# Strassen's identity on the gate and up products of a transformer layer, with weight sums on VectorE

**Profile.** How to read it: one execution, slowest core, us unless ns; L and a number is a source line. 1 busy time by engine, 2 the same in 40 slices (tenths; PEclk the granted TensorE clock), 3 DMA queues, 4 the chain that set the end, 5 groups by cost and what they waited for, 6 DMA issues and landing times.

```text
span 5154.9 us, 68481 instructions; the slowest of 8 cores (5139.8 to 5154.9 us)
## 1 busy us (share of the span) xinstructions
PE 4849.9 (94%) x24000; PEld 2296.2 (45%) x24000; DVE 1460.7 (28%) x2132; ACT 1299.2 (25%) x2435; POOL 777.5 (15%) x1258
## 2 busy tenths in 40 slices
PE   5788888898899898998999999999999999999999
PEld 1345444555345444443444444444444444444444
DVE  5744554455433555333000010001100000000000
ACT  4344445544401555655000000000000000000000
POOL 4411111111101333332000000000000000000000
PEclk8899999999999999999999999999999999999999
DMA  6312122212443555111445545456544444445554
GB/s 177 74 30 38 30 42 38 38 30 38 97 115 83 147 144 146 35 35 30 75 75 75 75 75 75 75 123 131 121 91 74 74 75 75 75 75 88 114 119 90
DMA packets 159250, 414.18 MB, mean 80 GB/s; under 512 B 17804, under 2 KB 34828, under 8 KB 158280
## 3 DMA queue, kind: packets, MB, share of 16 engines
q0 software_dynamic: 74896, 269.06, 32.9%
q1 hardware_dynamic: 83736, 138.65, 8.0%
q10 hardware_dynamic: 288, 2.10, 0.1%
HBM read 619.95 MB, written 58.81 MB: 132 GB/s over the span
## 4 chain that ended last, share of the span: by engine, by line
PE 83%; DVE 8%; issue 4%; ACT 2%; DMA 1%; POOL 1%; DVEq 0%; ACTq 0%; POOLq 0%; SPq 0%
PE ps L753 34%; PE ps L773 17%; PE ps L693 8%; PE ps L588 5%; PE ps L613 4%; PE ps L596 4%; PE ps L704 2%; PE ps L718 2%; PE ps L640 2%; PE ps L643 2%; DVE xf L979 1%; PE ps L623 1%; DVE ps L993 1%; DVE tr L990 1%; DVE tr L989 1%
## 5 line engine op out<-in xcount | busy, mean ns | idle before, releaser
L753 PE MATMUL ps<-hh,w 128*128 128x512 bf16 x8192 | 1808.9, 379 | 1.3 <-ACT sgt L934 1.3
L753 PEld LDWEIGHTS ps<-hh,w 128*128 128x128 bf16 x8192 | 801.4, 98 | 968.3 <-issue 2.2
L773 PE MATMUL ps<-gu,w 128*128 128x512 bf16 x4096 | 884.4, 379 | 0.0
L934 ACT ACTIVATE sgt<-ps 128x512 f32<-128x512 f32 x256 | 152.9, 597 | 2123.8 <-PE ps L760 2118.0
L1193 DVE TENSOR_TENSOR gu<-sgt,ps 128x512 bf16<-128x512 f32 x256 | 176.0, 688 | 1648.2 <-ACT sgt L934 1648.2
L773 PEld LDWEIGHTS ps<-gu,w 128*128 128x128 bf16 x4096 | 400.8, 98 | 483.3
L588 PE MATMUL ps<-xn,w 128*128 128x512 bf16 x2048 | 572.7, 388 | 40.6 <-POOL xn L1231 34.4
L693 PE MATMUL ps<-xn,w 128*128 128x512 bf16 x2048 | 601.7, 383 | 0.0
L898 ACT ACTIVATE pt<-ps,negb 128x512 bf16<-128x512 f32 (+3 forms) x640 | 383.5, 624 | 289.1 <-PE ps L704 286.7
L832 ACT ACTIVATE z<-ps 128x512 f32<-128x512 f32 (+3 forms) x640 | 336.5, 532 | 415.6 <-PE ps L623 337.5
L588 PEld LDWEIGHTS ps<-xn,w 128*128 128x128 bf16 x2048 | 199.0, 100 | 253.6 <-issue 68.3
(11 more groups left out here) (126 smaller groups left out, 3311.9 us busy)
## 6 DMA issues: line engine op xcount, KB each, us to landing
w<-wint POOLq DMA_DIRECT2D x128, 512.0 KB, 6.3
w<-wupt POOLq DMA_DIRECT2D x128, 512.0 KB, 6.7
w<-wdnt POOLq DMA_DIRECT2D x128, 512.0 KB, 6.5
xf<-xt SPq DMA_DIRECT2D x16, 1024.0 KB, 15.9
base_sp<-xt SPq DMA_DIRECT2D x64, 256.0 KB, 2.4
rx<-xt SPq DMA_DIRECT2D x64, 256.0 KB, 3.4
rb<-base_sp SPq DMA_DIRECT2D x64, 256.0 KB, 3.9
base_sp<-rb SPq DMA_DIRECT2D x64, 256.0 KB, 3.4
```

Of the source, the lines that this page charges most:

```text
L753: m = e.matmul(ps[b][:], w[:, jc * 128:(jc + 1) * 128], H2[jc][:, blk(i)], start=jc == 0, stop=kind == "up" and jc == NJ - 1)
L773: m = e.matmul(ps[b][:], w[:, f * 128:(f + 1) * 128], GU[fc][:, blk(i)], start=fc == 0, stop=fc == NFC - 1)
```

**Timings so far.**

- median of 3 runs: 5158.67 us (5158.26 to 5159.95)
- profiled execution, its own time: 5156.44 us
- its span, slowest core: 5154.9 us
- TensorE busy (share of the span): 4849.9 us (94%)
- VectorE busy: 1460.7 us (28%)
- ScalarE busy: 1299.2 us (25%)
- chain that ended last, by engine: PE 83%, DVE 8%, issue 4%, ACT 2%
- moved by DMA: 414.18 MB, mean 80 GB/s

**Task.**

```
xn  = layernorm(x)
x   = x + attn1(xn) + ffn(xn)          # attn1: 16 heads, rope, scores**4, causal, divided by their sum
# ffn, D = 2048, F = 8192, rank 16:
attn = softmax attention of rmsnorm(xn) (16 causal heads)
mod  = 0.1 * tanh(attn @ A)            # A: D x 16
h    = rmsnorm(xn)
gate = silu(h @ W_in.T + mod * (h @ A) @ B)
up   = h @ W_up.T
ffn  = xn + (gate * up) @ W_down.T
```

**Change tried.** Two feature chunks and the two token blocks of a half form one job, a 2x2 block product: weight blocks A11, A12, A21, A22 (two chunks by two halves of the 2048 inputs, 1024 columns each) against blocks B of the normalized rows. Strassen's identity gives it with seven products of 8 matmuls, where the plain form takes eight. Five weight sums or differences per job are made by VectorE while the job before runs; the combinations of the rows are made once per half, as the rows are normalized. Three products are copied out of PSUM by ScalarE, and VectorE combines them with the banks to the four blocks. The four rank-16 matmuls of a gate job read operands of 32 partitions, at partitions 0, 32, 64 and 96, and stand one after the other. The features are split in two (`ch`): after each half of the features the down product adds 32 chunks, so each output block is loaded, added to and stored twice per token half. Weights pass through three slots of 1 MB, one job each.

```diff
+def ffn_jobs():
+    for hf in range(2):
+        for ch in range(2):
+            for p in range(16):
+                yield "gate", hf, ch, p
+                yield "up", hf, ch, p
             for ic in range(16):
...
+                yield "down", hf, ch, ic
...
+        SUM = [[at(f"s{n}{i}", 1024, BF16, O_XN + (24 + 6 * i + 2 * j) * KB) for j, n in enumerate("abc")]
+               for i in range(2)]
+        GU = [at(f"gu{i}", 1024, BF16, O_XN + (36 + 2 * i) * KB) for i in range(32)]
...
+        R = [at(f"r{i}", 4096, BF16, O_W + 8 * i * KB) for i in range(NR)]
+        B11, B22, HA, HC = [at(f"h{n}", 4096, BF16, O_A + 8 * i * KB) for i, n in enumerate(("11", "22", "a", "c"))]
+        SN = [{n: at(f"sn{n}{i}", 512, F32, O_B + (6 * i + 2 * j) * KB) for j, n in enumerate("431")}
+              for i in range(2)]
...
+            def lin(hf):
                 for i in range(2):
...
+                    p = ps[LIN[hf][i]]
+                    if hf:
+                        pe.wait_ge(S["ob"], 32 * 2 - 2)
+                    else:
+                        pe.wait_ge(S["nr"], 128)
+                        pe.wait_ge(S["ev2"], ALL2)
                     pe.wait_ge(S["at"], 16)
...
+                    pe.wait_ge(S["h2"], H2_OPS[hf])
+                    parts = ((0, B11), (8, HC), (8, B11)) if i == 0 else ((0, HB), (0, B22), (8, B22))
+                    for r, (a0, blk8) in enumerate(parts):
+                        for j in range(8):
+                            m = e.matmul(p[:], AT[:, (a0 + j) * 16:(a0 + j) * 16 + 128], cols(blk8, j),
+                                         start=r == 0 and j == 0, stop=r == 2 and j == 7)
                     m.then_inc(S["lin"], 1)
...
+            def product(bank, lhs, rhs, first):
+                for j in range(8):
+                    m = e.matmul(ps[bank][:], lhs[:, j * 128:(j + 1) * 128], cols(rhs, j),
+                                 start=first and j == 0, stop=j == 7, skip_group_check=not first)
+                return m
+            def pair(n, job):
+                k = PAIR_NO[n]
+                kind, hf, ch, p = job
+                bk = banks(job)
+                r, (sa, sb, sc) = R[n % NR], SUM[k % 2]
+                if k >= 2:
+                    pe.wait_ge(S["fv"], 6 * (k - 1))
+                    if kind == "gate":
+                        pe.wait_ge(S["sg"], 4 * (k // 2))
+                    else:
+                        pe.wait_ge(S["gu"], 4 * (k // 2))
+                    if p == 0:
+                        pe.wait_ge(S["ob"], 32 * (2 * hf + ch) - (4 if kind == "gate" else 0))
+                elif k == 0:
+                    pe.wait_ge(S["ex"], NTL)
+                    pe.wait_ge(S["mod"], mod_no(H - 1, 3))
+                else:
+                    pe.wait_ge(S["m2"], 2)
+                pe.wait_ge(S[f"fw{n % NR}"], raw_done(n))
+                product(bk["21"], r[:, 3072:4096], HC, True).then_inc(S["fp"], 1)
+                product(bk["12"], r[:, 0:1024], HB, True).then_inc(S["fp"], 1)
+                pe.wait_ge(S["fs"], 5 * k + 1)
+                product(bk["11"], sa, HA, True).then_inc(S["fp"], 1)
+                pe.wait_ge(S["fs"], 5 * k + 2)
+                pe.wait_ge(S["sn"], 3 * k + 1)
+                product(bk["21"], sb, B11, False).then_inc(S["fp"], 1)
+                pe.wait_ge(S["fs"], 5 * k + 3)
+                pe.wait_ge(S["sn"], 3 * k + 2)
+                m = product(bk["12"], sc, B22, False)
+                if kind == "gate":
+                    g = 8 * ch + p // 2
+                    pe.wait_ge(S["sn"], 3 * k + 3)
+                    pe.wait_ge(S["m2"], 6 * hf + 6)
+                    pe.wait_ge(S[f"bb{g % 2}"], 16 * (8 * hf + g // 2 + 1))
+                    for q, c in enumerate(("11", "21", "12", "22")):
+                        f = (2 * (p % 2) + (c[0] == "2")) * 128
+                        m = e.matmul(ps[bk[c]][:], BB[g % 2][32 * q:32 * q + 32, f:f + 128],
+                                     M2[32 * q:32 * q + 32, :], start=c == "22", stop=True, skip_group_check=c != "22")
+                m.then_inc(S["fp"], 1)
+                pe.wait_ge(S["fs"], 5 * k + 4)
+                pe.wait_ge(S["sn"], 3 * k + 3)
+                product(bk["11"], r[:, 1024:2048], HE, False).then_inc(S["fp"], 1)
+                pe.wait_ge(S["fs"], 5 * k + 5)
+                product(bk["22"], r[:, 2048:3072], HD, kind == "up").then_inc(S["fp"], 1)
+            def down(n, job):
+                kind, hf, ch, ic = job
+                part = 2 * hf + ch
+                pe.wait_ge(S[f"fw{n % NR}"], raw_done(n))
+                for i in range(2):
+                    b = (2 * ic + i) % 8
+                    if ic == 0:
+                        pe.wait_ge(S["fv"], 6 * (32 * part + 31))
+                        pe.wait_ge(S["sg"], 64 * (part + 1))
+                    elif ic < 4:
+                        pe.wait_ge(S["gu"], 64 * (part + 1))
+                        pe.wait_ge(S["fv"], 6 * (32 * part + 32))
+                    else:
+                        pe.wait_ge(S["ob"], 2 * (DOWN_NO[n] - 4) + i + 1)
+                    for f in range(32):
+                        pe.wait_ge(S["gu"], 64 * part + 4 * (f // 2) + 4)
+                        m = e.matmul(ps[b][:], R[n % NR][:, f * 128:(f + 1) * 128], GU[f][:, blk(i)],
+                                     start=f == 0, stop=f == 31)
+                    m.then_inc(S["dn"], 1)
+            for n, job in enumerate(JOBS):
+                if job[0] == "gate" and job[2:] == (0, 0):
+                    lin(job[1])
+                if job[0] == "down":
+                    down(n, job)
+                else:
+                    pair(n, job)
...
+            def snap(k, which, bank):
+                act.wait_ge(S["fp"], 7 * k + "431".index(which) + 1)
+                e.activation(out=SN[k % 2][which][:], in_=ps[bank][:], func=AF.Copy).then_inc(S["sn"], 1)
+            def silu(dst, src):
+                e.activation(out=dst, in_=src, func=AF.Silu).then_inc(S["sg"], 1)
+            act.wait_ge(S["h2"], H2_OPS[0])
+            act.wait_ge(S["sv2"], NTL)
+            for n, job in enumerate(JOBS):
+                if job[0] == "down":
+                    continue
+                k, bk = PAIR_NO[n], banks(job)
+                if k >= 2:
+                    act.wait_ge(S["fv"], 6 * (k - 1))
+                    if job[0] == "up":
+                        act.wait_ge(S["gu"], 4 * (k // 2))
+                if job == ("gate", 1, 0, 0):
+                    act.wait_ge(S["h2"], H2_OPS[1])
+                snap(k, "4", bk["21"])
+                snap(k, "3", bk["12"])
+                snap(k, "1", bk["11"])
+                if job[0] == "gate":
+                    act.wait_ge(S["gu"], 4 * (k // 2))
+                    act.wait_ge(S["fv"], 6 * k + 2)
+                    silu(SG["12"][:], ps[bk["12"]][:])
+                    act.wait_ge(S["fv"], 6 * k + 3)
+                    silu(SG["21"][:], ps[bk["21"]][:])
+                    act.wait_ge(S["fv"], 6 * k + 4)
+                    silu(SG["11"][:], SG["11"][:])
+                    act.wait_ge(S["fv"], 6 * k + 6)
+                    silu(SG["22"][:], SG["22"][:])
...
+            def piece(kind, j, hf, src, sem, done):
                 dve.wait_ge(S["ln2"], 16)
...
+                dve.wait_ge(sem, done)
+                for i in range(2):
+                    dve.wait_ge(S[f"rh{i}"], 16 * (hf + 1))
+                if kind == "b11":
+                    scaled(cols(B11, j), src[:], j, hf, 0)
+                elif kind == "b22":
+                    scaled(cols(B22, j), src[:], 8 + j, hf, 1)
+                    mixed(cols(HA, j), cols(B11, j), cols(B22, j), ALU.add)
+                elif kind == "b12":
+                    scaled(src[:], src[:], j, hf, 1)
+                    mixed(cols(HB, j), src[:], cols(B22, j), ALU.subtract)
+                    mixed(cols(HD, j), src[:], cols(B11, j), ALU.add)
                 else:
...
+                    scaled(src[:], src[:], 8 + j, hf, 0)
+                    if "c" in kind:
+                        mixed(cols(HC, j), src[:], cols(B11, j), ALU.subtract)
+                    if "e" in kind:
+                        mixed(cols(HE, j), src[:], cols(B22, j), ALU.add)
+            def sums(n):
+                k = PAIR_NO[n]
+                r, (sa, sb, sc) = R[n % NR], SUM[k % 2]
+                a11, a12, a21, a22 = [r[:, 1024 * q:1024 * (q + 1)] for q in range(4)]
+                dve.wait_ge(S[f"fw{n % NR}"], raw_done(n))
+                dve.wait_ge(S["fp"], 7 * (k - 1))
+                e.tensor_tensor(out=sa[:], in0=a11, in1=a22, op=ALU.add).then_inc(S["fs"], 1)
+                e.tensor_tensor(out=sb[:], in0=a21, in1=a22, op=ALU.add).then_inc(S["fs"], 1)
+                e.tensor_tensor(out=sc[:], in0=a11, in1=a12, op=ALU.add).then_inc(S["fs"], 1)
+                e.tensor_tensor(out=a12, in0=a12, in1=a22, op=ALU.subtract).then_inc(S["fs"], 1)
```

(243 more changed lines are left out.)

175 lines of the change are left out of this document (45 added, 130 removed), and 3 rows, old and new, of the table SEMS.

**Effect.** Run time went down by 4.4%.

The changed kernel takes 4925.13, 4927.13 and 4951.89 us in three runs, and 4924.85 us in one more that is not in the median; the kernel before takes 5158.47 us (median of four). The ratio is 0.9562, 95% interval 0.953 to 0.9593.

The account below looks back on a forecast made before the run. TensorE was taken to set the time. From the kernel before, 220.8 us fewer for products, 6.9 more for projections and 41.4 fewer for bundles gave 4903 us; about 12 us of new waits made 4915, range 4890 to 4970.

Parts of the forecast that it names:

- Main cause: Gate and up jobs: seven products instead of eight, 1024 fewer TensorE matmuls at 0.2156 us each, 220.8 us less.
- the longer projections: Projections feeding the rank-16 term: 48 matmuls instead of 32 per half, 6.9 us more.
- The bundle term: Gate jobs: 256 rank-16 matmuls become 64 bundles of four; one slot per bundle saves 41.4 us, four slots nothing.
- New waits: Start of the two halves and turns to the down product: about 12 us of added waiting.
- VectorE hides: Gate and up pair: VectorE's 22.7 us fit beside 24.4 us of TensorE, so the added work should just hide.
- The way to the other side: Gate and up: 26 dependent VectorE operations wait 0.2 us each, pair 28.5 us, about 5170 us; chance of slower 0.06.

Follow-up runs that it names:

- run 4952: Third run of the changed kernel itself, with no further edit, against the kernel before at 5158.47 us: 4951.89 us.

**Why the prediction was right.**

The forecast was 4915 us, range 4890 to 4970, faster with a chance of 0.92. The kernel took 4925 and 4927 us (a third run 4952), against 5158 before; the ratio is 0.9562 (0.953 to 0.9593). Sign, size and main cause were right; the forecast was some 10 us low, by one term, the rank-16 matmuls.

- **Main cause: 1024 matmuls fewer on an engine without gaps.** The prediction priced them at 0.2156 us each, 220.8 us. With the eighth product put back into every job, and all the new VectorE work, copies and partial sums left in place, the kernel took 5149.65 us in its lowest run, 224.5 us more than the changed one and the same as before the change (ratio 1.0004, 0.9962 to 1.0046). So those matmuls carry the gain; the other terms, gains and losses, nearly cancel. The feed-forward part alone fell by 240.9 us (mean of the cores): 1024 x 0.216 = 221.2 from the products, 28.2 from the bundles of rank-16 matmuls, less 6.9 for the longer projections and about 2 us for the first of them at the lower clock, makes 240.5. The second half of the tokens, from its first projection matmul to its last down matmul, shows it free of scatter: 1361.2 us on every core before, 1239.6 us on every core after.

- **The bundle term was mis-sized.** The four rank-16 matmuls of a gate job (a bundle) each use a strip of 32 partitions. The prediction took such a bundle as one matmul slot in place of four, 41.4 us gained in 64 bundles. The four do run beside each other, starting 3 ns apart, but a bundle adds 0.422 us to the stream, about two slots: the first strip starts 0.312 us after the product before it and the next product 0.317 us after the strips, where whole-array matmuls follow each other every 0.216 us. With the same four calls over all 128 partitions every step was 0.216 us and the kernel took 4955.83 us, so the bundling is worth 28.2 us and the missing 13.2 us are the two changes of form. At both changes the next weights begin to load only 0.004 us ahead of their matmul, where the stream loads them 0.214 us ahead. The Trainium skill, "TensorEngine Tiling (Array Packing)" (Key Properties), says that changing the tiling mode drains TensorE. The 0.1 us on each side agrees with it. The factor of 3.07 that the prediction cited from the Trainium skill, "TensorE: Matmul & The Clock Gate" (Measured speedup vs the span model), was not reached in the stream: 0.864 against 0.422 us is a factor of 2.0.

- **New waits: the size was nearly right, by luck, and the place only in part.** The prediction had about 12 us, without a sum for it, spread over the starts of the two halves and the turns to the down product. It was 9.7 us ahead of the first projection and about 2 us in it, where TensorE ran at the lower clock at first: the last head of the attention, from its first score matmul to its last, took 30.9 us instead of 27.6, and the first projection started 6.5 us after the last score matmul instead of 2.1 (means of the cores); the rest lies in the heads before, where executions differ by as much. With the first projection waiting only for the row combinations that it reads, the wait at the projection fell by 3.0 us; with the first weight loads issued where GpSimd has no masks to make and the first sums moved behind the last tile, the last head was back at 28.0 us. The start of the second half and the turns to the down product cost nothing: the second half took 1239.6 us, and 32 gate and up pairs of 24.61 us, 2048 down and 48 projection matmuls of 0.2156 us make 1239.4.

- **VectorE hides, with more room than reckoned.** The prediction bounded a weight sum by 1.17 us, half the time of a 2048-column operation that reads one f32 operand, and got 22.7 us of VectorE per gate and up pair against 24.4 of TensorE. The sums took 0.685 us: 26 x 0.685 = 17.8 us against 24.61. The Trainium skill, "VectorE: DVE Perf Modes" (What auto-detection actually checks), says that the engine takes its 2x mode for 16-bit data if every tensor is 16-bit with step 1 or -1. An operation on 1024 such columns here took as long as one on 512 f32 columns (0.685 us), which agrees. The way to the other side, VectorE setting the pace at 28.5 us a pair and 5170 us in all (its own terms, 22.7 + 26 x 0.2, make 27.9 us, so about 5140), was far: with two reductions of 1.21 us added to every job (4.8 us per pair) the kernel took 4928.78 us, unchanged within 4 us, and VectorE was busy 84% of the stretch.

With these terms the prediction's own sum closes within the few us by which runs differ: 4903 + 13.2 + 9.7 + 2 = 4928 us, against 4925 and 4927 measured.

**What to carry to other kernels.**

Where an engine is busy without a gap at full clock, count the instructions that vanish and price each by the spacing of the stream, not by its duration; then ask of every engine that takes over the work whether its time per period still fits below the new, shorter period. Price a small matmul of another form together with its neighbours: the change of form costs on both sides, and here it ate a third of what the overlap would save (13.2 of 41.4 us). Look for the new waits where the added work meets a stage that was already short of slack, here the last head before the change of stage, rather than inside the steady stream.

**What the runs showed of the hardware.**

- Four matmuls on 32-partition strips, into four PSUM banks, start 3 ns apart; between whole-array matmuls, such a bundle adds 0.422 us, four whole-array ones 0.864. At each change of form the weights begin to load 0.004 us ahead of their matmul, within the whole-array stream 0.214 us ahead.
- A bf16 sum of 128x1024 takes 684 to 685 ns on VectorE, an f32 sum of 128x512 about the same (680 to 692); a reduction over 128x1024 bf16 takes 1211 ns.
- At the turn from attention to the feed-forward part the clock fell after TensorE had idled. On core 1, from 2400 to 2420 us, TensorE was busy 13.31 of 20 us, with one wait of 3.2 us, and the granted clock was 0.67. Later the first eight matmuls of the first projection, behind 5.0 us of waiting, took 3.57 us and later ones 1.89 for eight, so they ran at the lower level (1.2 GHz). From the first start to the last, the 48 matmuls of this projection took 12.1 us on this core, and the same ones in the second half, where TensorE had not idled, 10.1.

The stretch from 2400 us (columns as in the earlier trace rows) and the timeline rows (start us, length, group) of the first and third eight of that projection, core 1, changed kernel:

```profile
2400.00:2420.00 20.00, 13.31 (x42) 4.46 (x42) 12.86 (x23) 15.80 (x31) 10.81 (x18) 0.67 0.91 185
```
```profile
2440.12 3.57 PE L744 MATMUL ps<-h,at 128*128 128x512 bf16 x8 [4.96 <-DVE hd L1226]
...
2445.57 1.89 PE L744 MATMUL ps<-h,at 128*128 128x512 bf16 x8
```
